# A decoder layer: loading fold operands, the first expert's weights and its rows one stage ahead

**Profiler page.** The page is one execution under the profiler, slowest core; times in us unless marked ns, Lnnn a source line. Parts: engine busy times, 40 slices in busy tenths (PEclk is TensorE's granted clock), DMA queues, the critical chain, the costliest instruction groups (busy, mean ns, idle before and its releaser), DMA issues. The chain is left out here.

```text
span 3178.3 us, 59813 instructions
## 1 busy us (share of the span) xinstructions
PE 2982.6 (94%) x19718; PEld 2652.8 (83%) x19718; DVE 2149.7 (68%) x6566; ACT 1616.6 (51%) x4368; POOL 698.6 (22%) x738
## 2 busy tenths in 40 slices
PE   5999999999999996799999999999999997779798
PEld 4888989889899895588888898888888886368697
DVE  5666666666666664678787788788787786684332
ACT  4444444444444443455555555555655554523354
POOL 1000000000000000233333333333333331006266
PEclk8999999999999998899999999999999998889899
DMA  3000000000000003100000000000000002403376
GB/s 136 21 20 20 20 20 20 20 20 22 36 21 20 20 20 127 48 27 26 26 25 14 26 26 26 26 13 26 26 26 26 26 26 96 170 33 135 120 176 148
DMA packets 87523, 149.72 MB, mean 47 GB/s; under 512 B 10510, under 2 KB 24462, under 8 KB 86976
## 3 DMA queue, kind: packets, MB, share of 16 engines
q1 hardware_dynamic: 77328, 132.38, 11.8%
q0 software_dynamic: 10160, 16.93, 2.5%
HBM read 97.88 MB, written 60.70 MB: 50 GB/s over the span
## 5 line engine op out<-in xcount | busy, mean ns | idle before, releaser
L989 ACT ACTIVATE b_pr<-b_pr,b_top 128x256 f32<-128x256 f32 x518 | 259.6, 502 | 248.2 <-DVE b_top L1129 248.2
L544 POOL TENSOR_TENSOR a_res<-a_res,a_bp 128x512 f32<-128x512 f32 x32 | 40.9, 1280 | 1112.6 <-DVE a_pr L449 1112.6
L1272 POOL TENSOR_TENSOR b_qp_lo<-b_qplain,b_qp_hi 128x256 fp32r<-128x256 f32 x130 | 95.1, 732 | 800.0 <-ACT b_qplain L971 800.0
L995 ACT ACTIVATE b_pt_hi<-b_t_ps 128x512 fp32r<-128x512 f32 x258 | 154.4, 598 | 207.9 <-PE b_t_ps L1392 207.9
L340 ACT ACTIVATE a_pr<-a_pr,a_top 128x128 f32<-128x128 f32 x259 | 104.1, 402 | 282.5 <-DVE a_top L439 282.5
L1129 DVE CUSTOM_DVE_ANT_0 b_pr<-b_s_ps,b_mask 128x256 f32<-128x256 f32 x518 | 198.3, 421 | 71.7 <-PE b_s_ps L1382 67.5
L103 PE MATMUL b_o_ps<-b_wvo_hi,b_z_hi 128*128 128x512 f32 x512 | 210.7, 412 | 1.6
L103 PE MATMUL a_o_ps<-a_wp_hi,a_y_hi 128*128 128x512 f32 x512 | 204.5, 399 | 0.0
L105 PE MATMUL a_o_ps<-a_wp_hi,a_y_lo 128*128 128x512 f32 x512 | 202.7, 396 | 0.0
L104 PE MATMUL a_o_ps<-a_wp_lo,a_y_hi 128*128 128x512 f32 x512 | 202.5, 396 | 0.0
L105 PE MATMUL b_o_ps<-b_wvo_hi,b_z_lo 128*128 128x512 f32 x512 | 202.1, 395 | 0.0
(11 more groups left out here) (379 smaller groups left out, 11094.3 us busy)
## 6 DMA issues: line engine op xcount, KB each, us to landing
e_xin<-xg SPq DMA_DIRECT2D x8, 1300.0 KB, 9.8
b_xin<-x SPq DMA_DIRECT2D x18, 512.0 KB, 3.9
b_ctr<-in_ctx_t SPq DMA_DIRECT2D x18, 512.0 KB, 4.6
xg<-s_zeros SPq DMA_DIRECT2D x7, 1300.0 KB, 16.1
a_xin<-in_x SPq DMA_DIRECT2D x17, 512.0 KB, 3.3
a_res<-in_x SPq DMA_DIRECT2D x16, 512.0 KB, 4.0
x<-a_res SPq DMA_DIRECT2D x16, 512.0 KB, 2.8
b_res<-x SPq DMA_DIRECT2D x16, 512.0 KB, 3.6
```

What stands on the lines that cost most here:

```text
L989: last = act.activation(pr[n][:, t, :], pr[n][:, t, :], ACT.Exp, bias=top[n][:, t:t + 1], scale=-1.0, accum_out=rsum[n][:, t:t + 1])
L995: act.activation(pt[0][:, :, h % 2, :], t_ps[:].rearrange("p (k t) -> p k t", k=ST), ACT.Copy).then_inc(pt_hi, 1)
L1272: g.tensor_tensor(qp[1][:], qplain[:], qp[0][:].bitcast(F32), ALU.subtract).then_inc(qp_lo, 1)
```

**Timings so far.**

| what | value |
|---|---|
| median of 3 runs | 3180.09 us (3177.54 to 3182.09) |
| profiled execution | 3180.12 us, span 3178.3 us |
| TensorE matmul busy | 2982.6 us (94%) |
| VectorE, ScalarE, GpSimd busy | 2149.7 us (68%), 1616.6 us (51%), 698.6 us (22%) |
| longest wait of TensorE for the fold operands | 26.6 us, once |
| longest wait of TensorE for the first expert's rows | 14.5 us, once |

**Task.**

```python
x = x + _L0_attn_ref(_layernorm(x), W_lat, b_lat, W_d, b_d, W_proj, b_proj)     # 16 heads of 128, causal
x = x + _L0_xattn_ref(_layernorm(x), ctx_2048, itok, W_kvc, W_dq, W_uq, W_qr, W_uk, W_kr, W_uv, W_o)
x = x + _L0_ffn_ref(_layernorm(x), gate_w, expert_bias, shared_w1, shared_w2, routed_w1, routed_w2)
...
# in the cross attention: queries, keys and values come through small latents
kv_c = kv @ W_kvc
q_c = q @ W_dq
q_nope = (q_c @ W_uq).reshape(b, lq, H, HD)
k_nope = (kv_c @ W_uk).reshape(b, lk, H, HD)
v = (kv_c @ W_uv).reshape(b, lk, H, HD)
...
# in the mixture: a shared expert for every token, 7 experts of which each token takes two
aff = jax.nn.sigmoid(flat_x @ gate_w + expert_bias)
_, topk_idx = jax.lax.top_k(aff, TOP_K)
...
score = jnp.where(mask, aff, -1.0).T
_, sel_idx = jax.lax.top_k(score, capacity)      # capacity 585 tokens for each expert
inp = flat_x[sel_idx]
out = jax.vmap(_ffn)(inp, routed_w1, routed_w2)
return shared_sum + jnp.zeros_like(flat_x).at[sel_idx].add(out * w[:, :, None])
```

**Modification.** The four raw buffers of self attention are now held until cross attention ends. In batch 4 of self attention, SyncE loads the fold operands into them. The fold has four buffers for W_o in place of two, folds the queries first, and splits the plain weights after that. Some scratch tiles of cross attention lie in the raw buffers. In the shared stage the weights are split after four groups of tiles in place of two, and the first batch's rows are copied, transposed and split ahead of the ranks. The first expert's weights are loaded once the last logits are made, its rows once all scattered rows are sent; its buffers also serve earlier as scratch. Two sets of semaphores get a clear of their own.

```diff
--- the calls
+    raw = [held.enter_context(nc.sbuf_tensor(f"raw{n}", [P, 2048], F32)) for n in range(NRAW)]
...
+    r_uq = [raw[n][:].rearrange("p (h n) -> p h n", n=QX) for n in range(2)]
+    r_uk, r_uv = (raw[n][:].rearrange("p (h n) -> p h n", n=L) for n in (2, 3))
+
+    def load_cross(sp):
+        for n, part in enumerate(r_uq):
+            rows = a["uq_t"][n * H // 2 * P:(n + 1) * H // 2 * P, :]
+            sp.dma_start(part[:, :, 0:QC], rows.rearrange("(h p) n -> p h n", p=P)).then_inc(up_in, 16)
+            sp.dma_start(part[:, :, QC:], rows[:, P:QC].rearrange("(h p) n -> p h n", p=P)).then_inc(up_in, 16)
+        sp.dma_start(r_uk, a["uk_t"].rearrange("(h p) n -> p h n", p=P)).then_inc(up_in, 16)
+        sp.dma_start(r_uv, a["uv_t"].rearrange("(h p) n -> p h n", p=P)).then_inc(uv_in, 16)
...
+    held.close()
--- self_attention, SyncE
+                if ahead is not None:
+                    for n in range(len(pieces) - NRAW, len(pieces)):
+                        sp.wait_ge(*lo_done[n])
+                    ahead(sp)
...
+            with sp.Fori(AHEAD_AT, AHEAD_AT + 1) as i:
+                batch_of(i, prefetch)
--- cross_attention, the fold
-            r_uq, r_uk, r_uv = sb("uq", [P, H, QCC * P]), sb("uk", [P, H, L]), sb("uv", [P, H, L])
-            r_o = [sb(f"o{n}", [P, 4, D]) for n in range(2)]
+            r_o = [sb(f"o{n}", [P, 4, D]) for n in range(H // 4)]
...
-                sp.dma_start(r_uq[:, :, 0:QC], uq_t.rearrange("(h p) n -> p h n", p=P)).then_inc(up_in, 16)
-                sp.dma_start(r_uq[:, :, QC:], uq_t[:, P:QC].rearrange("(h p) n -> p h n", p=P)).then_inc(up_in, 16)
-                sp.dma_start(r_uk[:], uk_t.rearrange("(h p) n -> p h n", p=P)).then_inc(up_in, 16)
-                sp.dma_start(r_uv[:], uv_t.rearrange("(h p) n -> p h n", p=P)).then_inc(uv_in, 16)
                 for g in range(H // 4):
-                    if g >= 2:
-                        sp.wait_ge(fold_mm, 8 + 4 * (g - 1))
...
-                act.wait_ge(plain_in, 16 * 7)
-                for raw, _, hi, _, _ in plain:
-                    act.activation(hi, raw, ACT.Copy).then_inc(plain_hi, 1)
                 for n, (bank, _, hi, _, _) in enumerate(folded):
+                    if n == QUERIES:
+                        act.wait_ge(plain_in, 16 * 7)
+                        for raw, _, plain_hi_part, _, _ in plain:
+                            act.activation(plain_hi_part, raw, ACT.Copy).then_inc(plain_hi, 1)
...
-                pe.wait_ge(up_in, 48)
+                pe.wait_ge(up_in, 80)
--- shared_and_route
-    SPLIT_AT = 1
+    SPLIT_AT = 2
...
+            sp.wait_ge(wide_mm, NT // G)
+            first.load(sp, slice(0, 1), 1)
+            first.load(sp, slice(0, 1), 2)
...
+            with sp.Fori(0, B - 2) as i:
+                store(i)
+            sp.wait_ge(sent, 16 * 2 * NT)
+            first.load(sp, slice(0, 1), 0)
+            with sp.Fori(B - 2, B) as i:
+                store(i)
...
+            act.wait_ge(xn_ready, NT + 2 * G)
+            act.wait_ge(logit_mm, NT // G)
+            act.activation(xs[:], xn3[:, 0:ST, 0:D], ACT.Copy).then_inc(xs_ready, 1)
             act.wait_ge(logits_out, 1)
             act.activation(aff[:], logits[:], ACT.Sigmoid).then_inc(aff_ready, 1)
...
             v.tensor_tensor(logits[:], count_ps[:, 0:NT * EP].rearrange("p (t e) -> p t e", e=EP),
                             eb[:].rearrange("p (o e) -> p o e", o=1).to_broadcast(W), ALU.add).then_inc(logits_out, 1)
...
+            norm_t(Batch(Values(v), 0), 0)
+            norm_t(Batch(Values(v), 0), 1)
             v.wait_ge(aff_ready, 1)
...
-            norm_t(Batch(Values(v), 0), 0)
-            norm_t(Batch(Values(v), 0), 1)
             with v.Fori(0, SEARCHED) as i:
--- routed_experts, and the class Expert that holds its first buffers
+    def load(self, eng, e, which):
+        if which == 1:
+            eng.dma_start(self.r1[:].rearrange("p c u n f -> p c (u n f)"),
+                          self.w1[e].rearrange("o (c p) n -> p (o c) n", p=P)).then_inc(self.w1_in, 16)
+        elif which == 2:
+            eng.dma_start(self.r2[:], self.w2[e].rearrange("o (c p) n -> p (o c) n", p=P)).then_inc(self.w2_in, 16)
+        else:
+            eng.dma_start(self.xin[:], self.xg[e].rearrange("o (t p) d -> p (o t) d", p=P)).then_inc(self.x_in, 16)
...
-            sp.dma_start(ident[:], ident_in).then_inc(const_in, 16)
-            for which in (0, 1, 2):
-                load(sp, slice(0, 1), which)
```

More of the change, by code:

```diff
@@ L40 @@
 SEED = 2
+NRAW = 4
 class Values:
@@ L174, in whole, with self_attention @@
         return last
-def self_attention(nc, x, w_lat, b_lat, w_d, b_d, w_proj, b_proj, causal, ident_in, x1):
+def self_attention(nc, x, w_lat, b_lat, w_d, b_d, w_proj, b_proj, causal, ident_in, x1, raw, prefetch):
     scale = 1.0 / math.sqrt(L)
@@ L200, in self_attention @@
         wl = parts("wl", [P, DC, L])
-        NRAW = 4
-        raw = [sb(f"raw{n}", [P, 2048]) for n in range(NRAW)]
+        AHEAD_AT = 4
         raw_l = raw[0][:, 0:DC * L].rearrange("p (c n) -> p c n", c=DC)
@@ L290, in _, with batch_of @@
                 sp.dma_start(dst, src).then_inc(raw_in[n % NRAW], 16)
-            with sp.Fori(0, B) as i:
+            def batch_of(i, ahead=None):
                 val = Values(sp, i)
@@ L301, in _ @@
                 hold(sp, stored, out_stored, sp_step)
+            with sp.Fori(0, AHEAD_AT) as i:
+                batch_of(i)
+            with sp.Fori(AHEAD_AT, AHEAD_AT + 1) as i:
+                batch_of(i, prefetch)
+            with sp.Fori(AHEAD_AT + 1, B) as i:
+                batch_of(i)
         @block.scalar
@@ L677, in _, with cross_attention @@
                 projected(pair, H - 1, both[1:])
-def cross_attention(nc, x1, ctx_t, seg_cols, w_kvc, w_dq, uq_t, w_qr, uk_t, kr_uv, uv_t, w_o, trig, rot_cs, key_ids,
-                    ident_in, x2):
+def cross_attention(nc, x1, ctx_t, seg_cols, w_kvc, w_dq, w_qr, kr_uv, w_o, trig, rot_cs, key_ids, ident_in, x2,
+                    raw, r_uq, r_uk, r_uv, up_in, uv_in):
     scale = 1.0 / math.sqrt(L + R)
@@ L737, in cross_attention @@
             fold_ps = [ctx.enter_context(nc.psum_tensor(f"bw_ps{n}", [P, 512], F32)) for n in range(4)]
-            plain_in, up_in, uv_in, start_in = sem("plain_in"), sem("up_in"), sem("uv_in"), sem("start_in")
-            o_in = [sem(f"o_in{n}") for n in range(2)]
+            plain_in, start_in = sem("plain_in"), sem("start_in")
+            o_in = [sem(f"o_in{n}") for n in range(H // 4)]
             plain_hi, fold_mm, fold_hi, fold_lo = (
@@ L764, in cross_attention @@
                     folded.append((fold_ps[len(folded) % 4][:], *part))
+            QUERIES = len(folded)
             for h in range(H):
@@ L777, in _ @@
                 sp.dma_start(r_qr[QT:P, 1, :], w_qr[P:QC, :]).then_inc(plain_in, 16)
-                sp.dma_start(r_uq[:, :, 0:QC], uq_t.rearrange("(h p) n -> p h n", p=P)).then_inc(up_in, 16)
-                sp.dma_start(r_uq[:, :, QC:], uq_t[:, P:QC].rearrange("(h p) n -> p h n", p=P)).then_inc(up_in, 16)
-                sp.dma_start(r_uk[:], uk_t.rearrange("(h p) n -> p h n", p=P)).then_inc(up_in, 16)
-                sp.dma_start(r_uv[:], uv_t.rearrange("(h p) n -> p h n", p=P)).then_inc(uv_in, 16)
                 for g in range(H // 4):
-                    if g >= 2:
-                        sp.wait_ge(fold_mm, 8 + 4 * (g - 1))
[L785 to L794, removed]
+                    sp.dma_start(r_o[g][:], w_o[g * 4 * L:(g + 1) * 4 * L, :].rearrange(
+                        "(h p) n -> p h n", p=P)).then_inc(o_in[g], 16)
+                sp.dma_start(xin[:], rows_of(x1, slice(0, 1))).then_inc(start_in, 16)
+                sp.dma_start(ctr[:], context_of(slice(0, 1))).then_inc(start_in, 16)
+                for dst, src in ((segi, seg_cols), (ident, ident_in), (ids, key_ids)):
+                    sp.dma_start(dst[:], src).then_inc(start_in, 16)
+                for half in range(2):
+                    for n, dst in enumerate((kcos, ksin)):
+                        sp.dma_start(dst[half * R:(half + 1) * R, :], rot_cs[n][0:R, :]).then_inc(start_in, 16)
                 sp.wait_ge(start_in, 16 * 9)
@@ L807, in _ @@
             def _(v):
[L808 to L811, removed]
                 for n, (bank, rows, _, hi, lo) in enumerate(folded):
+                    if n == QUERIES:
+                        v.wait_ge(plain_in, 16 * 7)
+                        for k, (raw, raw_rows, _, raw_hi, raw_lo) in enumerate(plain):
+                            v.wait_ge(plain_hi, k + 1)
+                            v.tensor_tensor(raw_lo, raw[raw_rows], raw_hi.bitcast(F32), ALU.subtract)
                     v.wait_ge(fold_hi, n + 1)
@@ L825, in _ @@
                             last = pe.matmul(fold_ps[n % 4][:, k * L:(k + 1) * L],
-                                             r_uq[:, 4 * g + k, c * P:(c + 1) * P], r_uk[:, 4 * g + k, :],
```

(117 more changed lines are left out.)

**Effect.** Run time went down by 0.65%.

The changed kernel takes 3158.84 us (median of 4 runs, 3157.06 to 3161.6) against 3179.3 us before (median of 4, 3177.54 to 3182.09), 20.5 us less. The ratio is 0.9935, 95% interval 0.9923 to 0.9947. The profiled execution took 3161.6 us, the slowest of its four, beside 3180.12 us of the profiled one before; the two spans differ by 18.5 us.

A forecast was written before the change was run, and what follows sets the result against it. The prediction took TensorE to bound the kernel inside its three stages, with the change acting on the seams where TensorE idles. Terms: 15 + 1 + 6.5 - 1 = 21.5 us, so 3180 becomes about 3158.5 us, range 3152 to 3167.

The forecast's parts named there:

- The fold: First seam, entering cross attention: resident operands let the query fold hide behind the plain loads; gain about 15 us.
- The experts: Third seam, entry of the experts: with rows and weights resident, TensorE starts at about 2984, not 2990.59; gain 6 to 7 us.
- Two more clears with barriers: Two further semaphore clears with barriers, one at the very end: cost about 1 us together, by estimate.
- The ranks: Second seam: VectorE's 3.14 us idle disappears, about 2 us return waiting for the first rows; gain about 1 us.
- Splitting the shared weights later: Shared stage: splitting the weights later moves a stall without removing it; no gain counted.

**Why the prediction was right.**

**The total.** 3158.5 us was forecast and 3158.84 measured. The main cause is the fold: its operands are in place when cross attention starts, so that the query fold runs behind the plain loads, and the fold ends 14.8 us earlier (52.36 to 37.59 us, counted from the last addition of self attention). With the six loads put back into the fold, and all else kept, the kernel took 3179.26 us, a ratio of 1.0002 to the kernel before: its fold was 4.3 us longer than before the change, which together with the loss at the ranks below used up the gain at the experts. That the total was met so closely is partly luck. The terms as measured below add up to about 18.1 us, and the two profiled spans differ by 18.5, where the forecast added up to 21.5; the medians differ by 20.5, and their interval allows 17 to 24 us.

**The fold, forecast 15 us, measured 14.8.** The forecast took the plain weights' arrival (10.1 us after the first issue) as the new limit, with their split and 16 heads at 0.86 us behind it. So it went: the plain weights arrived after 10.4 us, then came the split, then the heads. The output weights kept up: TensorE's one wait of 3.8 us for them was over, at 1253.78, before VectorE had split the plain weights, at 1256.87. The full gain needs the loads and the order together. With the early loads and the plain weights split first, the fold ended 7.7 us later and the kernel took 3166.61 us. With the new order and the loads put back into the fold, the fold took 4.3 us longer than before the change, counted from the first issue. What the two further buffers of output weights are worth alone, no run shows.

**The experts, forecast 6 to 7 us, measured 6.3.** TensorE starts on the first expert's rows 7.99 us after the last addition of the shared stage in place of 14.32; with the three loads put back behind the barrier it was 13.69 us and the kernel took 3166.04 us.

**Two more clears with barriers, forecast about 1 us, measured about 0.3.** The forecast gave no row for this estimate. From the last store's issue of cross attention to the first load of the shared stage it is 8.01 us after and 7.69 before. At the very end none shows: the stretch from the first expert's transposes to the end is 0.66 us shorter.

**The ranks, forecast 1 us gained, measured 2.7 us lost.** This step failed, and the spread of the runs hid it. The step said that VectorE's 3.14 us of idleness for the first gate product would go and about 2 us of new waiting would come. That part held: the first gated product comes 16.64 us after the logits in place of 17.57, 0.9 us earlier. The step stopped there and took the work behind it to be as fast as before. With the rows ahead of the ranks, TensorE's first products run early at the lower clock (0.50, 1.2 GHz), then it waits 4.76 us for the first count, and its second products run at the lower clock too for 5.2 us. Before the change the two pairs stood back to back and the second ran at the higher clock (2.4 GHz). The second pair began at almost the same time, 17.97 us after the logits against 17.83, but took 5.17 us in place of 3.12, and so the second gated product came at 23.25 us in place of 21.05. Of the 2.7 us lost up to the last addition, 2.2 stand there already; the rest comes later, in part from VectorE's search loop, which takes 0.10 us more a batch.

With 34 matmuls whose results nothing reads put into that wait, the second product came at 20.65 us and the stretch from the logits to the last addition took 214.51 us in place of 217.42. With the old order and the old waits in the changed kernel it was 214.72, and 214.69 before the change. The loss is no accident of one execution: in three more runs that kept the new order (the fold's loads put back, the plain weights split first, the experts' loads put back) the stretch took 217.16 to 217.65 us. The Trainium skill, TensorE: Matmul & The Clock Gate, under HAM oscillation, describes a kernel whose matmuls are throttled again after each wait for a DMA and start cold. Here the wait is for VectorE; the trace agrees with the cold start, at 0.41 us a matmul behind the wait and 0.28 with the wait filled, but the products ahead of the wait ran at the lower clock as well.

**Splitting the shared weights later, forecast to move a stall without removing it.** ScalarE waits 8.44 us for the next group behind the split, 8.17 before; the stall stands two groups later.

**What to carry to other kernels.**

Where a stage begins with a long load and a short one, load the long one's operands in a stage with idle queues, and order the new stage so that what is resident runs behind what still has to arrive: here the early loads in the old order shortened the fold by 7.1 us, the new order without them lengthened it by 4.3, and both together gave 14.8. Moving work ahead of a wait for another engine is not free when TensorE does that work: look at what its clock is granted behind the wait, and follow the gain past the first instruction that comes early. When several terms are forecast, compare them stretch by stretch afterwards; here the total was met while one term had the wrong sign.

**What the runs showed of the hardware.**

In the changed kernel the granted clock rose while TensorE was idle, behind the products of the first shared batch. It was 0.50 through 5.3 us of continuous matmuls, 1.00 in the idle microseconds behind them, and 0.50 again before work resumed, so that none of these products ran at the higher level until 5 us into the second stretch of work.

The place of a table load of ScalarE moved with the waits ahead of the activation. With one wait in front of the sigmoid the 1.28 us load ran while ScalarE waited for the logits. With two further waits in front it ran behind the logits, and the first gated product came 1.9 us later (19.31 against 17.41): TensorE began its first products 1.1 us later, and its whole first pair ran at the lower clock, where with the one wait the last seven matmuls ran at 0.28 us. The Trainium skill, ScalarE: Activation LUTs, under What ACT_TABLE_LOAD costs, gives about 1283 ns for a load, and these rows agree with 1.28 us. The drain of about 1380 ns that it adds to every switch does not show here: the load stands 0.02 us behind the copy ahead of it and 0.01 us ahead of the sigmoid.

VectorE's turn of the search loop idles 0.31 us in the changed kernel where it idled 0.21 before, which makes a batch 13.30 us in place of 13.20. No run looked for the reason.
